# Expert layer of a sequence block on one core: later scatters on GpSimd, token sums over two turns on VectorE, gate factor in ScalarE's copy

## What was changed

- `CUTS` is (2, 4, 6, 7): the tiles are ordered by five classes of batches. `TFULL` becomes 2.
- GpSimd's first scatter of pair k also waits until TensorE's y of pair k+1 is done, and its second until TensorE has transposed `ta` of pair k+3, which is the group that follows that y in TensorE's order. At the end of the tiles both counts are capped.
- The gate factor is no longer in VectorE's `ta` (one `tensor_tensor` for both tiles) but in ScalarE's copy of y (one activation with a scale per tile). So `xt` is held until that copy: SyncE's load waits on `t_yc` in place of `t_a`.
- Token sums: batches 0 to 4 over two turns each in the last ten turns, all four quarters on VectorE, in two parts (first two adds; last add and statistics), one part per step. Batch 5 is summed in the drain steps, batches 6 and 7 after it as before. TensorE no longer sums inside the turns.
- GpSimd's power stays for batches 0 to 4; for 5 to 7 ScalarE takes a square root and VectorE the reciprocal. In `end`, the first half's scale is finished before the second half's statistics.
- SyncE: pads are issued together after turn 1, the second table after turn 2, the wait for all rows comes before turn 2; parts are loaded one quarter every second step.

```diff
-CUTS = (B // 2, B - 2, B - 1)
+CUTS = (2, 4, 6, 7)
...
+SPLIT = 2
+TURN_B = B - 3
+NSUM = NTURN - SPLIT * TURN_B
...
-        LAST_B = CUTS[1]
+        LAST_B = TURN_B + 1
...
         def on_pe(b, t):
-            return t == 1 or (t == 3 and in_tail(b))
+            return in_tail(b) and t % 2 == 1
...
+            for g in range(NSUM, NTURN):
+                group(g, g % 2, g // 2, (g - NSUM) // SPLIT)
             for j in range(AT_Y):
                 g = NTURN + j // PAIRS
                 turn(g, j % PAIRS, g % 2, g // 2)
-            if last:
-                for u in range(UNROLL):
-                    last(LAST_B, LAST_B % 2, LAST_B // 2, u)
-                end()
+                for u in range(2 * j, min(2 * j + 2, UNROLL)):
+                    last(TURN_B, TURN_B % 2, TURN_B // 2, u)
+            for u in range(UNROLL):
+                last(LAST_B, LAST_B % 2, LAST_B // 2, u)
+            end()
...
# SyncE
-                after(sp, t_a, 2 * (g * PAIRS + j + 1) - RING)
+                after(sp, t_yc, 2 * (g * PAIRS + j + 1) - RING)
...
+            def load_part(b, t):
+
+                if b:
+                    sp.wait_ge(ln_bn, TT * (B + b - 1) + t + 1)
+                at = (b * L + t * P) * PARTS
+                sp.dma_start(yb[t], parts_d[at:at + P * PARTS, :].rearrange("(p k) d -> p (k d)", k=PARTS)).then_inc(ld_last[t], 16)
...
# GpSimd
+            def behind(k, pairs):
+
+                return min(k + pairs + 1, NTURN * PAIRS) if isinstance(k, int) else k + pairs + 1
...
                     pool.wait_ge(t_goes, k + 1)
-                    pool.wait_ge(t_yc, k + 1)
+                    pool.wait_ge(t_yc, 2 * (k + 1))
+                    pool.wait_ge(t_y, behind(k, 1))
                     pool.sem_inc(pool_seen, 1)
                     for u in (2 * v, 2 * v + 1):
+                        if u % 2:
+                            pool.wait_ge(t_aT, behind(k, AT_Y - AT_A + 2))
+                            pool.sem_inc(pool_seen, 1)
                         pool.indirect_dma_start(
...
# TensorE
-                if b and j == 1:
-
-                    pe_e.wait_ge(t_alo, back(g, j, q, h, AT_Y)[4] + 1)
-                    sum_one(b[0], 1)
...
# ScalarE
-                    sc.copy(ty[:, 2 * v:2 * v + 2, :].rearrange("p a d -> p (a d)"), bank[6 + v % 2][:, :]).then_inc(t_yc, 1)
+                    for n, u in enumerate((2 * v, 2 * v + 1)):
+                        sc.activation(ty[:, u, :], bank[6 + v % 2][:, n * D:(n + 1) * D], ACT.Identity,
+                                      scale=xt[:, q_ * UNROLL + u, D:D + 1]).then_inc(t_yc, 1)
...
+            def drain_root(b):
+
+                act.wait_ge(ln_var, B + b + 1)
+                sc.activation(sd[:, :], var[:, :], ACT.Sqrt).then_inc(drain_sd, 1)
...
# VectorE
-                    for a in range(2):
-                        ve.scalar_tensor_tensor(ta[:, v % 2, a, :], bank[2 + v % 2][:, (2 * a + 1) * HID:(2 * a + 2) * HID],
-                                                xt[:, q_ * UNROLL + 2 * v + a, D:D + 1], tsl[:, v % 2, a, :],
-                                                ALU.mult, ALU.mult).then_inc(t_a, 1)
+                    ve.tensor_tensor(ta[:, v % 2, :, :], bank[2 + v % 2][:, :].rearrange("p (a n) -> p a n", a=2)[:, :, HID:],
+                                     tsl[:, v % 2, :, :], ALU.mult).then_inc(t_a, 1)
...
+            def sum_parts(b, q, t, part):
...
+                if part == 0:
...
+                    ve.tensor_tensor(src[:, 0:2 * D], src[:, 0:2 * D], src[:, 2 * D:4 * D], ALU.add).then_inc(f_add, 1)
+                    dve.wait_ge(f_add, n + 1)
+                    ve.tensor_tensor(dst, src[:, 0:D], src[:, D:2 * D], ALU.add).then_inc(f_add, 1)
+                if part == 1:
+                    dve.wait_ge(f_add, n + 2)
+                    ve.tensor_tensor(dst, dst, fifth, ALU.add).then_inc(f_add, 1)
+                    dve.wait_ge(f_add, n + 3)
+                    norm_stats(s1[q], t)
```

More of the change, by code:

```diff
@@ L565, in last, with pads @@
-            def last(b, q, h, u):
[L567 to L586, removed]
+            def pads():
+                sp.wait_ge(pad_made, 1)
+                for half in range(SPREAD):
+                    at = load_several(sp, pad_row[0:1, half * UNROLL:(half + 1) * UNROLL], UNROLL, f"pad{half}", NROWS - P)
+                    for u in range(UNROLL):
+                        pad(half * UNROLL + u, at[u])
@@ new lines, in between @@
+            def between(g):
+                if g == TFULL - 1:
+                    pads()
+                if g == TFULL:
+                    table_row(1)
+                if g == TFULL + 1:
+                    sp.wait_ge(tab_ready, 64)
+            def last(b, q, h, u):
+                if u == 1:
+                    if b == 0:
+                        for n in range(2):
+                            sp.wait_ge(stored[n], 16 * ACC_STORED[n])
+                    if in_tail(b) or q == 0:
+                        for n in range(UNROLL):
+                            sp.wait_ge(res_out[n], 16 * (most_tiles(b + 1 if in_tail(b) else b + 2) // UNROLL))
+                if u % 2:
+                    load_part(b, u // 2)
@@ L600, in end @@
                              ).then_inc(end_stored, 16)
-            tiles(sp, turn, 8, lambda g: g == 2 and table_row(1), last, end)
+            tiles(sp, turn, 4, between, last, end)
             sp.wait_ge(stored[0], 16 * (ACC_STORED[0] + B // 2))
@@ L713, in turn @@
                         ).then_inc(res_out[u], 16)
[L715 to L719, removed]
             def last(b, q, h, u):
-                if not is0(b) and u == 1:
-                    root(b - 1)
+                if 0 < b <= TURN_B and u == 0:
+                    pool.wait_ge(ln_var, B + b)
+                    pool.wait_ge(act_x1, TT * (B + b - 1))
+                    nc.gpsimd.tensor_tensor(out=rstd[:, :], in0=var[:, :], in1=mhalf[:, :], op=ALU.pow).then_inc(f_root, 1)
             def end():
[L728 to L733, removed]
+                pass
             tiles(pool, turn, 2, None, last, end)
@@ L1038, in sum_one @@
                     pe_e.wait_ge(ld_last[t], 16 * (b + 1))
-                if not is0(b) and not (t == 3 and b == LAST_B):
+                if is_last(b):
                     pe_e.wait_ge(act_sum, pe_sums(b - 1, t))
@@ L1236, in turn @@
                 if pair:
-                    g_, v, _, _, k = pair
+                    g_, v, q_, _, k = pair
                     act.wait_ge(t_y, k + 1)
@@ L1265, in last, with end_sqrt @@
                 t = u // 2
+                if b > TURN_B and u == 0:
+                    drain_root(b - 1)
                 if in_tail(b) and u % 2 and on_pe(b, t):
                     copy_sum(b, q, t)
[L1268 to L1271, removed]
+                if b:
+                    if u in (5, 6):
+                        finish(b - 1, 1 - q, h if q else h - 1, u - 5)
+                    if u == 7:
                         store(b - 1, 1 - q)
+            def drain_root(b):
+                act.wait_ge(ln_var, B + b + 1)
+                sc.activation(sd[:, :], var[:, :], ACT.Sqrt).then_inc(drain_sd, 1)
+            def end_sqrt(half):
+                at = slice(half * END_HALF, (half + 1) * END_HALF)
+                act.wait_ge(end_var, half + 1)
+                sc.activation(sd[:, at], var[:, at], ACT.Sqrt).then_inc(end_root, 1)
             def end():
                 q, t = END_B % 2, TT - 1
+                drain_root(LAST_B)
                 for half in range(2):
```

135 lines of the change are left out of this document (59 added, 76 removed).

## The program it belongs to

```python
x = layernorm(x + hyena(x))              # x: 8 batches x 512 tokens x 256, float32
probs = softmax(x @ gate_w.T)            # 16 experts
top_w, top_idx = top_k(probs, 4)         # 4 experts per token
top_w = top_w / top_w.sum(-1)
h1, h3 = x @ w1[e].T, x @ w3[e].T        # 256 -> 128
eout = (silu(h1) * h3) @ w2[e].T         # 128 -> 256
moe = sum over the token's 4 experts of top_w * eout
shared = (silu(x @ sw1.T) * (x @ sw3.T)) @ sw2.T
x = layernorm(x + moe + shared)
```

## The kernel as it stood

| what | value |
|---|---|
| runs, us | 669.71, 675.36, 675.32 (median 675.32) |
| profiled execution | 668.61 us; span 666.7 us |
| mean granted TensorE clock | 0.933 |
| TensorE busy | 567.7 us (85% of the span) |
| VectorE busy | 489.0 us (73%) |
| ScalarE busy | 346.5 us (52%) |
| GpSimd busy | 371.5 us (56%) |
| scatters of y on GpSimd (L709) | 144 of 988 ns, 142.3 us |
| first and last scatter of y start at | 388.11 and 645.99 us |

### Profiler output for the unedited kernel

How to read it: one execution, slowest core, us unless ns; L and a number is a source line. 1 busy time by engine, 2 the same in 40 slices (tenths; PEclk the granted TensorE clock), 3 DMA queues, 4 the chain that set the end, 5 groups by cost and what they waited for, 6 DMA issues and landing times. The chain is left out here.

```text
span 666.7 us, 11663 instructions
## 1 busy us (share of the span) xinstructions
PE 567.7 (85%) x3264; PEld 491.8 (74%) x3265; DVE 489.0 (73%) x1108; ACT 346.5 (52%) x698; POOL 371.5 (56%) x341
## 2 busy tenths in 40 slices
PE   5796998998989999998964888988899889899943
PEld 2685886887878786887653778988888779788832
DVE  5959698999989999999887453544444468897834
ACT  4534374657657584757082244544445445665533
POOL 0445132767667878675656655555554556565661
PEclk9998898998999999999966799898898999999987
DMA  7488110363324242219736447755445498999846
GB/s 269 128 215 228 32 64 31 107 238 109 119 97 141 80 142 94 103 69 308 255 111 198 134 139 209 206 159 158 143 150 150 135 330 263 351 326 349 299 167 213
DMA packets 72369, 117.02 MB, mean 176 GB/s; under 512 B 10006, under 2 KB 54103, under 8 KB 72026
## 3 DMA queue, kind: packets, MB, share of 16 engines
q1 hardware_dynamic: 43114, 62.38, 30.2%
q0 software_dynamic: 21136, 45.76, 20.2%
q10 hardware_dynamic: 8080, 8.41, 3.6%
HBM read 72.86 MB, written 47.87 MB: 181 GB/s over the span
## 5 line engine op out<-in xcount | busy, mean ns | idle before, releaser
L709 POOL DMA_INDIRECT token_parts<-ty,goes x144 | 142.3, 988 | 114.0 <-issue 111.9
L691 POOL DMA_INDIRECT expert_rows<-row,slot x112 | 115.9, 1035 | 58.6 <-issue 30.1
L958 PE MATMUL bank<-w_hi,xtT_hi 128*128 x288 | 90.5, 314 | 8.6 <-DVE xtT_lo L1670 8.1
L960 PE MATMUL bank<-w_hi,xtT_lo 128*128 x288 | 84.0, 292 | 0.8 <-issue 0.6
L959 PE MATMUL bank<-w_lo,xtT_hi 128*128 x288 | 83.8, 291 | 0.8 <-issue 0.7
L1662 DVE SCALAR_TENSOR_TENSOR ta<-bank,xt,tsl 128x128 f32<-128x128 f32 x144 | 43.5, 344 | 55.1 <-ACT tsl L1221 36.2
L1221 ACT ACTIVATE tsl<-bank 128x256 f32<-128x256 f32 x72 | 28.8, 400 | 81.8 <-PE bank L960 35.4
L958 PEld LDWEIGHTS bank<-w_hi,xtT_hi 128*128 128x128 f32 x288 | 57.1, 198 | 11.7 <-issue 11.3
L750 PE MATMUL bank<-zt,mats 128*128 128x256 f32 x256 | 59.1, 386 | 6.4 <-DVE slot L1567 6.4
L1670 DVE TENSOR_TENSOR xtT_lo<-bank,xtT_hi 128x512 fp32r<-128x512 f32 x72 | 49.1, 683 | 20.9 <-issue 15.5
L863 PE MATMUL bank<-mats,Y 128*128 128x256 f32 x256 | 58.5, 387 | 3.1 <-DVE Y L1429 1.8
(11 more groups left out here) (207 smaller groups left out, 1437.1 us busy)
## 6 DMA issues: line engine op xcount, KB each, us to landing
xt<-expert_rows SPq DMA_DIRECT2D x144, 129.0 KB
row<-token_parts SPq DMA_DIRECT2D x21, 640.0 KB
row_last<-token_parts SPq DMA_DIRECT2D x7, 640.0 KB
xT<-in_xT SPq DMA_DIRECT2D x8, 512.0 KB
xtok<-in_x SPq DMA_DIRECT2D x8, 512.0 KB, 3.5
w_hi<-in_w POOLq DMA_DIRECT2D x1, 4096.0 KB, 15.9
w_lo<-in_w SPq DMA_DIRECT2D x4, 1024.0 KB, 6.7
xT_hi<-in_xT POOLq DMA_DIRECT2D x7, 512.0 KB
```

The lines of the kernel that those rows point to most:

```text
L691: pool.indirect_dma_start(out=rows_d, out_offset=bass.IndirectOffsetOnAxis(ap=slot[q][:, n:n + 1], axis=0), in_=src[:, n // TOPK, n % TOPK ...
L709: pool.indirect_dma_start(out=parts_d, out_offset=bass.IndirectOffsetOnAxis(ap=goes[:, q_ * UNROLL + u:q_ * UNROLL + u + 1].bitcast(U32), ...
L958: te_.matmul(ps, x_hi, w_hi, start=first, stop=False)
L960: return te_.matmul(ps, x_lo, w_hi, start=False, stop=last)
```

## On the chip

Change in run time: -3.2%.

The changed kernel took 653.00 us (median of 4 runs, 647.79 to 655.24) beside 674.57 us for the kernel before on that chip (4 runs, 669.71 to 675.36): a ratio of 0.9684, 95% interval [0.9603, 0.9764]. Two more sets on other chips gave 0.9676 [0.9615, 0.9737] and 0.9661 [0.9603, 0.9719]. The forecast was 650.

The account below looks back on a forecast made before the run. Bound: TensorE's signals held back while GpSimd's scatters run, not TensorE itself. From the profiled 668.6 us: -28.8 (pace), +2.0 (scatters beside adds), +1.3 (end) gives 643.1; with 6.7 up to the median, 650 us; range 621 to 684.

Parts of the forecast that it names:

- Held signals, runs of four: GpSimd's consecutive scatters hold back TensorE's increments until the run ends; with runs of four, 3.25 us per pair; chance 0.45.
- -28.8 us: Pace of all 62 pairs, before and beside the sums: 3.25 us each, 201.2 us against 230.
- +2.0: GpSimd's scatters beside VectorE's adds: 28 more of them, each 0.073 us slower, +2.0 us.
- 9.1 us: Upper cost of six more quarters on VectorE, if its two-input adds and GpSimd's SBUF reads exclude each other.
- Two waits that I priced at 0: ScalarE waiting for landed scatters before refilling goes, and TensorE waiting for loads of xt: each forecast to cost 0.
- 9.7 us: SyncE's loads of xt issued three steps of 3.25 us ahead, against 6.61 us for the slowest load: cost 0.
- Sums off TensorE: Six token sums of 2.43 us leave TensorE, 14.6 us; their gain was counted inside the -28.8 us.
- Gate factor at 0: Moving the gate factor from VectorE's ta to ScalarE's copy of y: forecast 0.
- bound of -8.4 us: Best case of the gate factor's move: VectorE's 0.27 us on each of 31 run restarts.
- The end, +1.3 (0 to 2.5): After the tiles: GpSimd up to one pair (2.5 us) further behind, half of it taken, +1.3 us.
- The free run: Rival: the second scatter's wait keeps runs to two at most, TensorE runs at 2.78 us per pair, 621 us; chance 0.20.
- The handshake rival: Rival: each pair's scatters wait for signals the pair before holds back, 3.96 us per pair, 694 us; chance 0.17.

Follow-up runs that it names:

- e1: The changed kernel without the two new waits of GpSimd's scatters: 673.04 us, ratio 0.9889 to the kernel before.
- e4: The changed kernel with y stored by SyncE in plain transfers to fixed places instead of GpSimd's scatters: 621.03 us, ratio 0.9125 to the kernel before.
- e5: The changed kernel with GpSimd's second wait put on t_h instead of t_aT: 649.23 us, beside 651.96 us of the changed kernel on the same chip.
- e10: The changed kernel without the first of the two waits (t_y), the wait on t_aT kept: 652.97 us, beside 659.00 us of the changed kernel.
- e6: The changed kernel with ScalarE's copy of goes three pairs later, run twice: 651.64 and 657.77 us, beside 651.96 and 659.00 us of the changed kernel.
- e3: The changed kernel with the gate factor back on VectorE and loads of xt waiting on t_a again: 652.45 us, ratio 0.9583 to the kernel before.
- e2: The kernel before with the two new waits of GpSimd's scatters alone: 673.70 us, ratio 0.9900 to the kernel before.
- e7: The changed kernel with GpSimd's indirect scatters made plain transfers to fixed places, issued by GpSimd behind the same waits: 626.78 us, ratio 0.9334 to the kernel before.

## Looking back

### Why the prediction was right, and where it was off

- **Held signals, runs of four: right before the sums.** The beat was put together as 0.80 + 3.80 + 1.89 = 6.49 us for two pairs; measured 0.87 + 3.80 + 1.89, 6.6 us. The first stretch has 77.8 / 24 = 3.24 us per pair against 3.25 forecast (3.26 and 3.30 in two more executions). e1 shows that it is the waits, e4 that it is GpSimd's scatters that hold the signals. Some of the hit is luck: I took runs of four because they lay nearest, and e5 and e10 have the same pace with runs of one to five and one to six, so the length of the runs does not explain it. Nor is it needed that y of the next pair ends the wait, as I had it: e10 does without. And beside the sums the runs were not all of at most four.
- **The mis-sized term is the -28.8 us**, because it gave both stretches 3.25. In the sums' stretches it is (54.0 + 81.0) / 39 = 3.46, or 39 x 0.21 = 8.2 us more. Of this the scatters beside the sums are a part. My +2.0 counted only the 28 scatters that are new there, but 3.25 came from rows without sums, so it lacks the surcharge of all of them:

```profile
467.00:602.00 135.00, 78.29 (x78) 0.96 0.83 261
```

  78 scatters (L716 alone) of 1.004 us, 0.045 us over the earlier trace rows, 3.5 us if all of it is in the beat. The 9.1 us that I had estimated by the rule of the Trainium skill ("SBUF — State Buffer", section "Who interferes with whom") are not reached: all 144 scatters together took 142.3 us before and take 143.2. What else there is was not fully taken apart. Two waits that I priced at 0 and named as what would show me wrong are there: `goes` behind landing scatters (21.0 us in 12 waits; 9.3 and 10.3 us in two more executions) and TensorE behind loads of `xt` (6.4 us in 8). For the first I took 1.9 us to land, which no row ahead shows (the earlier trace rows has 2.5 us from the last scatter to the load that waits for it); in the sums' stretch, at a DMA share of 0.83, the chain of the changed kernel has more than three times that, and a load of `xt` beside it:

```profile
498.85 6.10 DMA token_parts<-ty,goes
...
549.35 6.52 DMA xt<-expert_rows
```

  The load takes what I had allowed (6.61 us, from a stretch with a DMA share of 0.88), so the lead was not the 9.7 us that I had counted on; why is open. e6 shows the first wait to be 3.5 to 5 us of the stretch. e3, without the second, takes 133.3 us there, the changed kernel 134.2 to 136.2, so the second is worth some 3 us at most.
- **Sums off TensorE: right in sign; the size depends on the waits.** The surcharge inside the -28.8 was 26 x 0.30 = 7.8 us. Without the waits the last 39 pairs gain 4.0 us (145.4 us before, 141.4 in e1); with them 17.1 us (152.1 in e2, 135.0 changed); e1 and e2 ran on another chip. What I did not see is that the waits alone would lose on these sums what they win before (e2).
- **Gate factor at 0: not settled.** The pace of e3 agrees with 0, its ratio with a loss of up to 1%, and the loads' shorter lead, which I also priced at 0, does make TensorE wait (10.1 us in 12 times against none). No gain is shown, and nothing near the bound of -8.4 us.
- **The end, +1.3 (0 to 2.5): too small.** Measured +3.7 in the profiled executions and 45.0 and 44.9 us against 40.2 in the other two, on other chips. I took GpSimd to be half a pair further behind; its last scatter comes 3.1 us later. e10 takes 3.5 us of it away by dropping one wait, so that wait is the likelier cause; the power of batch 4, now ahead of GpSimd's last eight scatters (1.03 us), was not tried by itself.
- **Sum.** Forecast -25.5 us between the profiled executions, measured -20.8; on medians -25.3 against -21.6. The free run (621 us) did not come: it needs scatters that don't hold the signals. That e4 then measures 621.03 us is luck: it ran on a chip where the kernel before takes 679.61 us (its ratio would make 616 of 674.57), and its pace is 2.81 us before the sums but (45.8 + 70.6) / 39 = 2.98 in them. The handshake rival did not come either: no run of twos sets the pace.

### What to carry to other kernels

Where an engine stands far longer than its producer's work explains, measure the delay from the release back to what the *other* engines were doing: here it was 1.89 us behind the last scatter of a run, in both kernels, and the next pace followed from it to 0.05 us per pair. A queue that delays others can be paced by one wait in it. Here its own issue time (2.53 us per pair) and that wait then made the beat, and of what was tried only another form of the transfers (e4, e7) went clearly below it. Take the time of a transfer that somebody waits for from the stretch with the highest DMA share: a landing that I took at 1.9 us was 6.10 us there.

### What the runs showed of the hardware

- TensorE's signals reach ScalarE 0.03 us after the matmul when GpSimd scatters nothing (e4), 0.04 us while GpSimd issues a plain transfer (e7), and up to 3.0 us late (427.38 to 430.38) in and behind a run of four indirect transfers. The pace before the sums is 2.81, 2.81 and 3.24 us per pair.
- Before the sums the granted clock was 0.93 and 0.94 of 2.4 GHz in the kernel before and e1, and 1.00 in all the others, e10 with its runs of six included. TensorE was busy there for 76.79 of 88.50 us before and for 70.27 of 77.80 us in the changed kernel. What of the gain is the clock's was not told apart; it is not all, since in the last stretch the clock went from 1.00 to 0.94 and the 23 pairs still took 9.9 us less.
